# Two attention layers on eight cores: second layer's denominators from a column of ones in the values

## The diff under test

Once a group's keys and guard weights are made, feature 63 of its rows in `values[1]` is overwritten with ones, so row 63 of the second layer's accumulator (and row 127 of its other half) holds the sum of the probabilities. The count matmuls of the second layer and the copies and turns of its `sums` are gone. Feature 63 of a normalised row is minus the sum of the other 63, so the weight matrix is folded once, at the start (`fold_weights`, `fold_ident`), and the last turn multiplies by 65 columns: 64 outputs and the denominator. The core's own rows get their feature 63 back ahead of the residual (`own_last`). The buffers of probabilities come free by `spent` instead of `counted` in the second layer, and the steps at which the last group's results, its guard and their copies are issued are moved.

```diff
     LAST_ACC_AT, LAST_DEN_AT = 2, 4
-    LAST_AT = 9
-    LAST_EXP_NEG_AT, LAST_SQUARES_AT, LAST_WEIGHTS_AT = 8, 10, 14
-    LAST_SUMS_AT, LAST_KEEP_SUMS_AT, LAST_TURN_AT, LAST_GUARD_AT = 12, 16, 16, 19
+    LAST_AT = 12
+    LAST_EXP_NEG_AT, LAST_SQUARES_AT, LATER_WEIGHTS_AT, LAST_WEIGHTS_AT = 11, 14, 13, 19
+    LAST_SUMS_AT, LAST_KEEP_SUMS_AT, LAST_TURN_AT, LAST_GUARD_AT = 16, 21, 20, 26
...
         pairs_ident = sb("pairs_ident", [P, F], F32)
+        fold_ident = sb("fold_ident", [P, P], F32)
+        fold = sb("fold", [P, F + 1], F32)
+        own_last = sb("own_last", [P, GT, 1], F32)
         den_rows = sb("den_rows", [P, 1], F32)
...
-            return 2 if m == 0 else m + 3 if m < G - 1 else (11, 13, 14)[m - G + 1]
+            return 2 if m == 0 else m + 3 if m < G - 1 else 11
-            return score[0] if c == 14 else acc[(0, 1, 0, 0, 1, 0, 1, 0, 1, 0, 0, 1, 1, 0)[c]]
+            return acc[(0, 1, 0, 0, 1, 0, 1, 0, 1, 0, 0, 1, 1)[c]]
...
-            return acc[m % 2][:, B // 2:].rearrange("p (t f) -> p t f", t=GT)
+            if m < FIRST:
+                return acc[m % 2][:, B // 2:].rearrange("p (t f) -> p t f", t=GT)
+            return folded(m)[:, :, 0:F]
+
+        def folded(m):
+
+            return acc[m % 2][:, B - GT * (F + 1):].rearrange("p (t f) -> p t f", t=GT)
-            return acc[m % 2][:, P:P + GT] if m < LAST else score[0][:, 0:GT]
+            return acc[m % 2][:, P:P + GT] if m < FIRST else folded(m)[:, :, F]
...
                            rows_of(g) + 3)
+                    pool.tensor_scalar(own_last[:, :, :], values[1][:, OWN, F - 1:F], 1.0, None,
+                                       ALU.mult).then_inc(own_last_kept, 1)
+                    pool.wait_ge(own_last_kept, 1)
+                put_ones(g)
+
+            def put_ones(g):
+
+                pool.memset(values[1][:, queries_at(g), F - 1:F], 1.0).then_inc(ones_put, 1)
...
             add_keys(G - 1)
+            pool.wait_ge(normed, G)
+            put_ones(G - 1)
             join_keys()
...
-                    act.wait_ge(counted, (k - PROBS) // QUADS + 1)
+                    if k - PROBS < G * T:
+                        act.wait_ge(counted, (k - PROBS) // QUADS + 1)
+                    else:
+                        act.wait_ge(spent, k - PROBS - G * T + 1)
                 n, jt = divmod(k, T)
...
                                      ).then_inc(parts_exped, 1)
+
+            def keep_fold():
+                act.wait_ge(fold_done, 1)
+                nc.scalar.copy(fold[:, 0:F], acc[1][:, 0:F]).then_inc(fold_made, 1)
...
                     keep_sum()
-                if n >= 2 and jt == (WEIGHTS_AT if n < G else LAST_WEIGHTS_AT - 1):
+                    keep_fold()
+                if n >= 2 and jt == (WEIGHTS_AT if n < G else LATER_WEIGHTS_AT):
                     make_weights1(n - 2)
...
                         keep_acc(FIRST)
-                    if jt == SPLIT + 4:
-                        keep_sums(den=FIRST)
                     if jt == SPLIT + 7:
...
             exp_parts()
-            keep_sums(den=LAST)
             keep_acc(LAST)
...
+            def own_rows_back():
+
+                dve.wait_ge(own_last_kept, 1)
+                dve.wait_ge(used, FIRST + 1)
+                step(dve.tensor_copy(values[1][:, OWN, F - 1:F], own_last[:, :, :]))
+
             def join_parts():
                 dve.wait_ge(parts_exped, 1)
-                dve.wait_ge(sums_turned, den_copy(FIRST) + 1)
+                dve.wait_ge(turn_done, FIRST + 1)
                 dve.wait_ge(sum_done, 2)
                 dve.wait_ge(normed, G)
-                at = step(dve.tensor_tensor(tmp_a[:, :, :], over(acc[FIRST % 2][:, P + F:2 * P], GT),
+                at = step(dve.tensor_tensor(tmp_a[:, :, :], over(acc[FIRST % 2][:, P:P + F], GT),
                                             wide(empty), ALU.mult))
                 dve.wait_ge(dve_step, at)
-                dve.wait_ge(turn_done, FIRST + 1)
                 for t in range(GT):
                                                        in1=tmp_a[:, t, :], op0=ALU.mult, op1=ALU.add))
-                dve.wait_ge(sums_turned, den_copy(LAST) + 1)
+                dve.wait_ge(turn_done, LAST + 1)
                 dve.wait_ge(dve_step, at)
...
                                   AX.X, ALU.add).then_inc(turners_made, 1)
+                dve.wait_ge(dve_step, steps[0])
+                step(dve.tensor_copy(fold[:, F:F + 1], pairs_ident[:, F - 1:F]))
+                mine(dve.tensor_scalar(fold_ident[:, :], ident[:, :], ident[:, F - 1:F], None,
+                                       ALU.subtract))
+                dve.memset(fold_ident[:, F - 1:F], 0.0).then_inc(fold_ident_made, 1)
+                dve.memset(fold_ident[:, P - 1:P], 0.0).then_inc(fold_ident_made, 1)
...
                         pass
-                    guards = guard(LAST)
-                if n == G and LAST_GUARD_AT <= jt < SPLIT - 1:
-                    for _ in range(3):
-                        next(guards, None)
-                if n == G and jt == SPLIT - 1:
-                    for _ in guards:
+                    for _ in guard(LAST):
                         pass
             weigh_parts()
+            own_rows_back()
             join_parts()
...
                     pe.wait_ge(sum_kept, 1)
+                    pe.wait_ge(fold_made, 1)
                 elif m - 1 in LATE or m == LAST:
...
                     pe.wait_ge(far_rows_kept, 1)
-                if n == G and jt == (G - 1) * GT:
-
-                    pe.wait_ge(normed, G)
+                if n == G and jt % GT == 0:
+
+                    pe.wait_ge(ones_put, jt // GT + 1)
                 h = k % 2 * HALF
                     ins.then_inc(used, 1)
+                elif G * T <= k < STEPS - PROBS:
+                    ins.then_inc(spent, 1)
...
                                             ident[:, :])
+                    elif m == G - 1:
+                        last = pe.matmul(turned(m)[:, t, :], acc_sb[:, t, :], pairs_ident[:, :],
+                                         start=True, stop=True)
                     else:
-                        last = pe.matmul(turned(m)[:, t, :], acc_sb[:, t, :],
-                                         pairs_ident[:, :] if m == G - 1 else w1T_sb,
+                        last = pe.matmul(folded(m)[:, t, :], acc_sb[:, t, :], fold[:, :],
                                          start=True, stop=True)
...
                           ).then_inc(sum_done, 1)
+
+            def fold_weights():
+
+                pe.wait_ge(turners_made, 1)
+                pe.wait_ge(fold_ident_made, 2)
+                pe.matmul(acc[1][:, 0:F], fold_ident[:, :], w1T_sb, start=True, stop=True
+                          ).then_inc(fold_done, 1)
...
                 pe.wait_ge(sum_T_kept, 1)
-                pe.matmul(acc[FIRST % 2][:, P + F:2 * P], sum_T[:, :], w1T_sb[0:F, :], start=True,
+                pe.matmul(acc[FIRST % 2][:, P:P + F], sum_T[:, :], w1T_sb[0:F, :], start=True,
                           stop=True).then_inc(sum_done, 1)
...
                     sum_over_partitions()
+                    fold_weights()
                 if 0 < n < G and jt == TURN_AT:
...
                 if jt == SPLIT + QUADS:
-                    turn_den(FIRST)
                     sum_results()
-                count_quad(k - QUADS)
                 if jt == 0:
+                    count_quad(k - QUADS)
                     turn(G - 1)
...
-            pe.wait_ge(exped, STEPS)
-            count_quad(STEPS - QUADS)
             for i in range(2, QUADS):
                 use(STEPS - QUADS + i)
-            turn_den(LAST)
             turn(LAST)
```

More of the change, by code:

```diff
@@ L201, in two_attention_layers @@
         primed = sem("primed")
+        ones_put = sem("ones_put")
+        own_last_kept = sem("own_last_kept")
+        fold_ident_made = sem("fold_ident_made")
+        fold_done = sem("fold_done")
+        fold_made = sem("fold_made")
+        spent = sem("spent")
         guard_done = sem("guard_done")
```

## The program it belongs to

```python
def layer0(item, entity, adj, W, a):
    s = (item @ W) @ a[:F]
    d = (entity @ W) @ a[F:]
    e = leaky_relu(s[:, None] + d[None, :], 0.2)
    p = softmax(where(adj > 0, e, -9e15), axis=1)
    return elu(p @ entity + item)

def layer1(h, adj, W, a):
    Wh = h @ W.T
    e = leaky_relu((Wh @ a[:F])[:, None] + (Wh @ a[F:])[None, :], 0.2)
    p = softmax(where(adj > 0, e, -9e15), axis=1)
    return elu(p @ Wh)

x = layernorm(x + layer0(x, entities, adj, W0, a0))
x = layernorm(x + layer1(x, adj, W1, a1))
```

## Baseline

| what | value |
|---|---|
| median of 3 runs (lowest to highest) | 348.79 us (346.94 to 348.92) |
| span of the profiled execution, slowest core | 347.3 us |
| spans of the 8 cores | 342.7 to 347.3 us |
| busy share of the span | PE 89%, DVE 80%, ACT 64%, POOL 41% |
| 300 to 320 us, busy of 20 us | PE 18.92, DVE 17.44, ACT 13.21, POOL 8.59 |
| 320 to 340 us, busy of 20 us | PE 18.42, DVE 11.14, ACT 10.15, POOL 0.00 |
| mean of one score, L951 on DVE, whole span | 821 ns |
| turn of denominators, L1414 on PE (8 records) | 1.05 us |

### One profiled run, no edit

How to read it: one execution, slowest core, us unless ns; L and a number is a source line. 1 busy time by engine, 2 the same in 40 slices (tenths; PEclk the granted TensorE clock), 3 DMA queues, 4 the chain that set the end, 5 groups by cost and what they waited for, 6 DMA issues and landing times.

```text
span 347.3 us, 5674 instructions; the slowest of 8 cores (342.7 to 347.3 us)
## 1 busy us (share of the span) xinstructions
PE 309.8 (89%) x1948; PEld 91.0 (26%) x1948; DVE 279.1 (80%) x562; ACT 220.8 (64%) x435; POOL 141.0 (41%) x202
## 2 busy tenths in 40 slices
PE   3254779989999999999999999999999999999990
PEld 2011322322222222222222222223222222422340
DVE  2682268479988899989989998998999989889725
ACT  0020067638777678877867877786798777676730
POOL 8870000031133831864492286429227831724001
PEclk9999969989999999999999999999999999999997
DMA  8999999999999997699499789940000000000000
GB/s 174 182 166 165 183 188 172 175 189 172 176 169 170 166 175 131 120 177 166 93 164 173 147 123 169 161 96 2 1 3 0 0 2 0 2 2 0 2 0 15
DMA packets 6490, 37.95 MB, mean 109 GB/s; under 512 B 746, under 2 KB 1150, under 8 KB 2238
## 3 DMA queue, kind: packets, MB, share of 16 engines
q0 software_dynamic: 4608, 33.56, 57.0%
q1 hardware_dynamic: 1854, 4.04, 5.4%
HBM read 71.01 MB, written 0.14 MB: 205 GB/s over the span
## 4 chain that ended last, share of the span: by engine, by line
PE 59%; DVE 12%; issue 10%; DMA 10%; ACT 4%; POOL 4%; POOLq 0%; ACTq 0%; DVEq 0%
PE acc L1367 27%; PE sums L1380 13%; DMA edges<-in_adj_dram 10%; DVE score L951 9%; PE score L1346 8%; PE sums L1313 3%; ACT probs L601 2%; PE acc L1337 2%; POOL values L466 2%; PE acc L1313 1%; PE acc L1323 1%; PE acc L1401 1%; DVE logs L877 1%; POOL edges L394 1%; PE acc L1453 0%
## 5 line engine op out<-in xcount | busy, mean ns | idle before, releaser
L951 DVE SCALAR_TENSOR_TENSOR score<-s_row,nd_col,edges 128x512 f32<-128x512 f32 x288 | 225.0, 821 | 25.2 <-ACT probs L601 22.6
L601 ACT ACTIVATE probs<-score,d_col 128x512 f32<-128x512 f32 x288 | 182.6, 689 | 61.7 <-PE score L1346 61.7
L1367 PE MATMUL acc<-probs,values 128*64 128x512 f32 x576 | 142.1, 612 | 0.0
L1380 PE MATMUL sums<-probs,den_ones 128*9 128x512 f32 x576 | 71.0, 606 | 0.0
L1346 PE MATMUL score<-u_rows,ones_b 32*128 32x512 bf16 x288 | 51.1, 389 | 6.8 <-DVE score L951 5.2
L1367 PEld LDWEIGHTS acc<-probs,values 128*64 128x64 f32 x576 | 35.4, 137 | 59.4 <-issue 47.6
L394 POOL DMA_DIRECT2D edges<-in_adj_dram x32 | 18.0, 574 | 71.8 <-DVE score L951 71.0
L1346 PEld LDWEIGHTS score<-u_rows,ones_b 32*128 32x128 bf16 x288 | 12.9, 91 | 82.8 <-DVE score L951 59.2
L1313 PE MATMUL sums<-edges,guard_weights 128*8 128x512 bf16 x192 | 14.3, 419 | 8.0 <-DMA edges<-in_adj_dram 7.4
L660 ACT COPY sums_sb<-sums 128x512 f32<-128x512 f32 x11 | 6.5, 591 | 23.0 <-PE sums L1313 20.1
L1380 PEld LDWEIGHTS sums<-probs,den_ones 128*9 128x9 f32 x576 | 12.0, 90 | 29.8 <-issue 29.7
(11 more groups left out here) (211 smaller groups left out, 272.3 us busy)
## 6 DMA issues: line engine op xcount, KB each, us to landing
edges<-in_adj_dram POOLq DMA_DIRECT2D x32, 1024.0 KB, 27.5
s_row<-far_rows_dram SPq DMA_DIRECT2D x5, 256.0 KB, 5.9
values<-in_entities_dram SPq DMA_DIRECT2D x1, 1024.0 KB, 7.8
x<-in_nodes_dram SPq DMA_DIRECT2D x1, 640.0 KB, 18.1
nodes_T_sb<-in_nodes_T_dram SPq DMA_DIRECT2D x3, 128.0 KB, 12.2
x<-in_nodes_dram SPq DMA_DIRECT2D x1, 256.0 KB, 11.1
x<-in_nodes_dram SPq DMA_DIRECT2D x1, 128.0 KB, 18.9
out_dram<-values SPq DMA_DIRECT2D x1, 128.0 KB, 1.7
```

Of the source, the lines that this page charges most:

```text
L601: nc.scalar.activation(probs[:, k % PROBS, :], score[k % BANKS][:, :], ACT.Exp, bias=d_col[:, layer_of(n), jt:jt + 1], scale=BIG).then_inc ...
L951: dve.scalar_tensor_tensor(out=score[k % BANKS][:, :], in0=s_row[:, n % 2, :], scalar=nd8_col[:, layer_of(n), jt:jt + 1], in1=edges[:, edg ...
L1367: ins = pe.matmul(acc[m % 2][h:h + HALF, :], values[layer_of(n)][:, jt, :], probs[:, k % PROBS, :], start=k < first_step(m) + 2, stop=k >= ...
L1380: last = pe.matmul(sums[q * QUAD:q * QUAD + WINDOWS + 1, :], den_ones[:, :], probs[:, (b * QUADS + q) % PROBS, :], start=b * QUADS == firs ...
```

## Expected

In the second layer TensorE sets the pace, then VectorE's chain to the guard of tiles 24 to 31 ends last. 2.8 us later, 4.2 us removed, 1.0 us back: about -0.4 us, so 348.4 us, range 345.8 to 351.2.

## Measured

Change in run time: +0.49%.

| | before | after |
|---|---|---|
| median of 20 runs (lowest to highest), us | 348.39 (346.94 to 352.64) | 350.34 (347.92 to 353.34) |
| ratio, 95% interval | | 1.0049 (1.0033 to 1.0065) |
| span of the profiled execution, us | 347.3 | 350.0 |

A forecast was written before the change was run, and what follows sets the result against it.

The forecast's parts named there:

- The moved steps delay fill 24 by 2.8 us: Second layer, VectorE's chain to the guard of tiles 24 to 31: fill 24 starts near 327.0 instead of 324.24, 2.8 us later.
- three quads of counts and one turn of denominators leave TensorE, 4.2 us: From fill 24 to the last value matmul's end, 12.8 us, nearly all TensorE: removed work takes off about 4.2 us.
- The denominators behind the last turn cost 1.0 us: After the matmuls: five small VectorE steps that overlapped the last turn now stand behind it, 1.0 us back.
- The 10 us taken from TensorE, counts and two turns, become a wait: Second layer: 64 count records, about 8.5 us, and two denominator turns of about 1 us each leave TensorE, becoming a wait.
- The strongest way to the other side: Last group: GpSimd's work slows scores 19 to 26 by 0.25 us each, guard wait grows 2 to 4 us: 352 us.
- Folding weights, copies and ones are off the path: Folding matmul, its copy and constants come early while edge transfers set the pace; idle GpSimd does the memsets: no cost.

## Looking back

### Why the prediction was wrong

The forecast was 348.4 us, 0.4 us less than before, most likely within 1%. Measured were 350.34 us against 348.39 (ratio 1.0049, 1.0033 to 1.0065): inside the range, but slower by more than the measurement is uncertain, not faster.

**The main cause.** TensorE's work became slower when it became less. Of the 64 records of counts that went, 40 had kept TensorE busy while the last group's results and, from them, the guard of tiles 24 to 31 were made and handed over, and the moved steps (the results begin after step 12 instead of 9) made that guard later. TensorE waited, and its granted clock fell from 1.00 (2.4 GHz) to 0.50 (1.2 GHz): four value steps took up to 3.68 us instead of 1.94. Two losses together, late guard and slow clock, were more than the removal gave. In the stretch from the turn of the last group's accumulator to the end, 47.1 us before, the removal alone would give 3.1 us (44.0 us with the steps put back and TensorE kept busy on matmuls that nothing reads), the moved steps take back 2.2 (46.2 us with the moved steps and TensorE kept busy), and the slow clock takes 1.9 to 2.5 us on seven cores and 5.2 on the slowest (48.1 to 48.7 and 51.4 us in the profiled execution of the change itself). Neither loss alone is the whole. With only the steps put back the kernel took 349.2 us (ratio 1.001): the clock still fell on all eight cores, which cost six of them 1.1 to 1.3 us and two of them, where it stayed at 0.50 behind fill 24 (the first matmul that needs that guard), 5.2. With only TensorE kept busy it took 348.35 us (1.001); with both, 347.15 us (0.9922, 0.9893 to 0.9952). Why the clock falls at one moment on one core and at another on the next is not shown.

Point by point:

- *The moved steps delay fill 24 by 2.8 us, since the results of the last group wait for three more scores and 14 instead of 12 scores then lie in the chain.* Right while the clock held: with TensorE kept busy the delay was 2.2 us (26.28 against 24.08 us from the turn), and with the steps moved and the counts kept 2.3 us on the one core whose clock held; that kernel took 352.53 us (1.010). In the change, with the clock falling, it was 3.0 us on core 0 and 4.6 us on core 5, the slowest. On core 5 a quad of value steps of 3.68 us stood in TensorE's order between the guard's end at 323.74 us and its spreading at 325.35.
- *From fill 24 on, three quads of counts and one turn of denominators leave TensorE, 4.2 us.* This is the step that failed. It took every matmul that stays at its old duration, and so at the old clock. With TensorE kept busy the stretch from fill 24 to the last copy of the accumulator did take 3.95 us less (8.87 instead of 12.82). In the change it took 10.23 us on core 0 and 11.76 on core 5, so only 2.6 and 1.1 us of the gain arrived. On core 2 all of it arrived, but there the slow clock lay ahead of fill 24, which came 4.7 us late.
- *The denominators behind the last turn cost 1.0 us.* Right: the tail from the last copy of the accumulator to the end grew from 10.24 to about 11.03 us, 0.8 us.
- *The 10 us taken from TensorE, counts and two turns, become a wait.* Right, and not drawn to its end: the forecast priced the wait as idle time, whereas the time of the work after it rose too. Most of the 10 us never could be gained: without the counts, with the steps put back and TensorE kept busy, fill 24 starts 24.09 us after the turn, and with the counts, in the kernel before, 24.08. So the five of the eight quads of counts that stood before fill 24 had cost nothing.
- *The strongest way to the other side, GpSimd slowing scores 19 to 26 by 0.25 us each.* Not in that size, and nothing new: on core 5 these eight scores, from 314.76 us, took 6.92 us, 0.87 us each, where the median of the 15 scores from 305 to 325 us is 0.75 us. That is 0.9 us in all; before, four scores beside the same work of GpSimd took 3.94 us, also 0.9 us more than 0.75 us each.
- *Folding weights, copies and ones are off the path.* Nothing contradicts it: the same work is in the kernel with a ratio of 0.9922.

The sum as forecast, -0.4 us, stands for a kernel whose clock holds; with TensorE kept busy the changed kernel gained 0.9 us in this stretch. That the measured time fell inside the range says nothing for the mechanism, as the slow clock is in none of its terms.

### What to carry to other kernels

Before taking work from an engine that is 90% busy, find the chain that it will wait for: here 64 records left TensorE and only the part behind the guard could be gained. Then ask what the wait does to the engine itself: on TensorE new idle time went with half the clock for the work that followed (0.50 instead of 1.00), so look at the granted clock of every core by window, and price the matmuls behind a new wait at both levels. When a schedule is moved along with such a change, measure each alone and with the clock held; with the steps put back alone the time of the slowest of eight cores hid a gain of 1.8 to 2.1 us that six of them showed.

### What the runs showed of the hardware

In the change's slowest core the clock fell to 0.50 during 311 to 312 us, after TensorE had been busy 0.83, 0.25 and 0.23 us in three successive microseconds; its longest single wait there was 1.09 us. It stayed at 0.50 until about 325 us, although TensorE was busy 3.00 of 3.00 us from 313 on, 1.64 of 2 from 316 on, 1.75 of 3 from 318 on and 4.00 of 4.00 from 321 on. The fall outlasted the waits before it by far. The Trainium skill, page "TensorE: Matmul & The Clock Gate", section "What's actually happening", says that the low clock is the default and that activity of the engine releases the high one. The runs agree in direction, with 0.50 and 1.00 as the two levels: adding matmuls that nobody reads raised the clock of 310 to 330 us, 0.62 to 0.75 in the change, to 1.00 on all eight cores. But on the change's slowest core it was not released at once: the 13 us at 0.50 above were busy ones for the most part.

When it falls differs from core to core under one program: with the steps moved and the counts kept, one core held 1.00 from 320 to 330 us and seven showed 0.83, at a price of 1.5 us; with the counts gone and the steps put back, two cores fell at such a time that the stretch took 49.2 us, the others 45.1 to 45.3. The time before, 47.09 to 47.17 us for this stretch on eight cores, had no such spread.
